# Attention runs 16 steps ahead of the feed-forward in place of 17, with one transposing transfer moved within its step

### What is the reference?

```python
x = x + xattn(layernorm(x), ctx, ctx, q_norm_w, k_norm_w, w_out)   # x: 32 x 128 x 512, ctx: 32 x 128 x 128
x = x + ffn(layernorm(x), gate_w, up_w, down_w)
# xattn: RMS norms, rotary turn, 16 query heads on 4 key heads of 32, causal softmax, product with w_out.T
# ffn:   mx(silu(mx(x) @ mx(gate_w).T) * (mx(x) @ mx(up_w).T)) @ mx(down_w).T, inner size 2048
# mx:    blocks of 32 values, each scaled by max_abs / 448 and rounded to float8_e4m3fn
```

### What was edited?

`LEAD` is 16 in place of 17 and `EARLY` 23 in place of 24. The transfer of `xp` is issued one step earlier with respect to its attention unit, which is in the step that writes `xp`, and it is the last item of that step in the SP list. Because `kc = c + LEAD`, all once-a-tile work of attention moves by one step against the feed-forward units: work of `tile_live(p)` was in steps with `c % 4 == (p - 1) % 4` and is now in those with `c % 4 == p % 4`.

```diff
-LEAD = 17
-EARLY = 24
+LEAD = 16
+EARLY = 23
 GROUP = 8
...
-                if tile_live(15):
-                    ge(sp, xql_ready, b + kc - 15 + 4)
-                    sp.sem_inc(sp_waited, 1)
-                    ge(sp, u_ready, b + kc - 15 - 4)
-                    sp.sem_inc(sp_waited, 1)
-                    sp.dma_start_transpose(xq[((kc - 15) // 4) % 2], xp.rearrange("p w n -> p (w n)")
-                                           ).then_inc(xq_in[((kc - 15) // 4) % 2], 16)
-
                 if ffn_live(b, c - 1):
                     ge(sp, hlo_ready, b + c)
...
                     sp.dma_start_transpose(pt[kc % 2], pp.rearrange("p w n -> p (w n)")
                                            ).then_inc(pt_in[kc % 2], 16)
+
+                if tile_live(14):
+                    ge(sp, xql_ready, b + kc - 14 + 4)
+                    sp.sem_inc(sp_waited, 1)
+                    ge(sp, u_ready, b + kc - 14 - 4)
+                    sp.sem_inc(sp_waited, 1)
+                    sp.dma_start_transpose(xq[((kc - 14) // 4) % 2], xp.rearrange("p w n -> p (w n)")
+                                           ).then_inc(xq_in[((kc - 14) // 4) % 2], 16)
```

### What does the profiler show before the change?

How to read it: one execution, slowest core, us unless ns; L and a number is a source line. 1 busy time by engine, 2 the same in 40 slices (tenths; PEclk the granted TensorE clock), 3 DMA queues, 4 the chain that set the end, 5 groups by cost and what they waited for, 6 DMA issues and landing times.

```text
span 1385.1 us, 26127 instructions
## 1 busy us (share of the span) xinstructions
PE 1233.0 (89%) x7302; PEld 604.8 (44%) x7302; DVE 1112.8 (80%) x2190; ACT 760.6 (55%) x1593; POOL 1037.8 (75%) x966
## 2 busy tenths in 40 slices
PE   0345557999999999999999999999999999999997
PEld 0123333444444444444444444444444444444442
DVE  7988774888888888888888888888888888776553
ACT  1458875565566555555555555555556555553321
POOL 3659995887877877778887788877788888765552
PEclk9995667999999999999999999999999999999998
DMA  9726753666555665555655655655666666663322
GB/s 316 294 54 164 155 120 65 128 128 129 125 129 120 134 130 127 127 121 125 133 127 126 131 131 130 131 126 127 134 134 129 132 128 119 128 121 74 61 54 53
DMA packets 467286, 177.40 MB, mean 128 GB/s; under 512 B 431904, under 2 KB 436384, under 8 KB 466208
## 3 DMA queue, kind: packets, MB, share of 16 engines
q1 hardware_dynamic: 467232, 176.77, 57.8%
HBM read 55.05 MB, written 16.78 MB: 52 GB/s over the span
## 4 chain that ended last, share of the span: by engine, by line
POOL 31%; issue 20%; DVE 18%; PE 15%; ACT 9%; DMA 4%; SPq 2%; POOLq 1%; DVEq 1%; ACTq 0%
POOL area L821 8%; POOL area L836 5%; DVE area L977 3%; POOL area L847 3%; DVE area L975 3%; DMA area<-area 2%; POOL area L869 2%; POOL area L867 2%; POOL area L852 2%; POOL area L871 2%; DVE area L961 1%; DVE area L941 1%; DVE area L1066 1%; POOL area L826 1%; DVE area L969 1%
## 5 line engine op out<-in xcount | busy, mean ns | idle before, releaser
L686 ACT ACTIVATE bk_ht<-area 128x512 f32<-128x512 f32 x128 | 77.0, 602 | 293.1 <-POOL area L836 293.1
L821 POOL TENSOR_TENSOR area<-area 128x512 f32<-128x512 f32 x128 | 135.5, 1059 | 125.7 <-DVE area L977 125.6
L826 POOL TENSOR_TENSOR area<-area 128x512 f16<-128x512 f32 x128 | 148.1, 1157 | 99.6 <-ACT area L715 99.6
L626 PE MATMUL bk_acc<-down_t,area 128*128 128x512 f16 x512 | 195.3, 381 | 13.2 <-DVE area L969 6.9
L626 PE MATMUL bk_gate<-gate_t,area 128*128 128x512 f16 x512 | 195.0, 381 | 1.0 <-ACT down_t L785 0.7
L628 PE MATMUL bk_acc<-down_t,area 128*128 128x512 f16 x512 | 195.1, 381 | 0.0
L627 PE MATMUL bk_acc<-down_t,area 128*128 128x512 f16 x512 | 195.1, 381 | 0.0
L627 PE MATMUL bk_gate<-gate_t,area 128*128 128x512 f16 x512 | 194.8, 380 | 0.0
L628 PE MATMUL bk_gate<-gate_t,area 128*128 128x512 f16 x512 | 194.8, 380 | 0.0
L626 PE MATMUL bk_up<-up_t,area 128*128 128x512 f16 x512 | 194.0, 379 | 0.0
L627 PE MATMUL bk_up<-up_t,area 128*128 128x512 f16 x512 | 194.0, 379 | 0.0
(11 more groups left out here) (180 smaller groups left out, 2767.5 us busy)
## 6 DMA issues: line engine op xcount, KB each, us to landing
area<-in_x_dram SPq DMA_DIRECT2D x64, 256.0 KB, 3.0
area<-area SPq DMA_TRANSPOSE x576, 3.1
x_scratch<-area SPq DMA_DIRECT2D x32, 256.0 KB, 2.2
area<-x_scratch SPq DMA_DIRECT2D x32, 256.0 KB, 3.1
out_dram<-area SPq DMA_DIRECT2D x32, 256.0 KB, 2.2
gate_t<-in_L_ffn_gate_w_dram SPq DMA_DIRECT2D x4, 1024.0 KB, 10.2
up_t<-in_L_ffn_up_w_dram SPq DMA_DIRECT2D x1, 4096.0 KB, 17.4
down_t<-in_L_ffn_down_w_dram SPq DMA_DIRECT2D x1, 4096.0 KB, 18.9
```

The lines of the kernel that those rows point to most:

```text
L626: pe.matmul(dst, lhs_hi, rhs_hi, start=start, stop=False)
L821: nc.gpsimd.tensor_tensor(blocks(hd), blocks(yq[(c - 1) % 2]), spread(hm[(c - 1) % 2], NB), ALU.mult).then_inc(hd_ready, 1)
L826: nc.gpsimd.tensor_tensor(hdp[:, 1, :], hd, hdp[:, 0, :], ALU.subtract).then_inc(hlo_ready, 1)
```

### What were the times without the change?

| what | value |
|---|---|
| time, median of 3 | 1386.36 us |
| profiled execution: its own time, its span | 1387.01 us, 1385.1 us |
| busy: PE, DVE, POOL, ACT | 1233.0, 1112.8, 1037.8, 760.6 us |
| first gate product of a step with feed-forward (PE L626) | starts at 223.64 us |
| transposing transfers, from issue to landing | median 3.1 us |
| POOL L847 and L852, once a tile, near 213 us | 1.54 us each |

### What did the forecast say?

The prediction took POOL to bound setup and PE the loop. Setup -5, attention step +1.4 and L969 -3.5 made -7.1 us; with 1.3 us kept for stalls it forecast 1380.5 us, between 1374.5 and 1387.0.

### Did it help?

Faster: a run takes 1.2% less time than it did.

The changed kernel takes 1369.2 us (median of 4, 1368.23 to 1370.72) against 1385.93 us before (median of 4): ratio 0.9882, 95% interval 0.9868 to 0.9897.

What follows compares the result with a forecast made beforehand.

Steps and rivals of the forecast that it cites:

- In the loop PE bounds the kernel: 317.55 of 320 us.: Middle of the loop: PE is busy 317.55 of 320 us and so sets the time there.
- The gain from L969, taken as 3.5 us: Loop: PE loses 6.9 us in all at VectorE's L969, which frees bk_acc; most should go, 3.5 us taken.
- Setup 4.2 to 6.9 us shorter, 5 taken: Setup, where POOL is busy 36.71 of 40 us: one attention step less ends it 4.2 to 6.9 us earlier.
- 1.4 us given back for the attention step that moves: Loop: one step with attention, 9.07 us, replaces a feed-forward step without, 7.66 us, costing 1.4 us.
- 1.3 us for stalls on the later transfer: Loop: xp's later transfer has about one microsecond to spare before the gate product; 1.3 us kept for occasional stalls.
- The stall of 0.4 us that was feared in each tile: Strongest way to slower: late transfer stalls PE at the gate product in some 28 tiles, 11 us, ending at 1391; slower 0.13.

### Why was the prediction wrong?

The main cause of the measured outcome: the loop before was not bound by PE, but by a ring of dependences through POOL, ACT and VectorE that took 36.19 us a tile, and PE's own work takes 35.77. The change shifts the once-a-tile attention work by one step against the feed-forward steps. That took VectorE's residual sum of 0.74 us (L969) out of the stretch of the ring in which VectorE works without a pause, and PE bounds the loop since: 71.53 us in place of 72.40 for each two tiles, 9.8 us over steps 8 to 104. A reduction of 0.68 us added to the changed kernel where the residual sum had stood with respect to the tile brought the cycle back to 72.50 us and the time to 1382.07; two steps away from there, ahead of the step that holds most of VectorE's once-a-tile work, VectorE idles, and there it left both as they were, 71.53 and 1369.1. The second part of the gain is the setup (all that lies ahead of the first gate product of a feed-forward step), 6.3 us, and the third the first eight steps behind it, 2.2 us.

- **"In the loop PE bounds the kernel: 317.55 of 320 us."** This is the step that failed. A PE busy 99% of a stretch looked like the bound. The chain of waits had PE at 15% and POOL at 31%, and through one tile of the loop it ran from POOL's L821 to the same line 36.19 us later without PE. Had the change only moved work among the engines' idle times, a true PE bound would have left the loop as it was.
- **The gain from L969, taken as 3.5 us: mis-sized, and with the wrong mechanism.** The forecast took the 6.9 us that PE idled there as all there was and half of it as the gain; the loop gave 9.8 us. Two things hid the size. The idle time misses part of each wait, as a matmul's record lasts 0.38 us and the next one starts 0.216 us on, so 0.16 us of each wait count as busy: at the wait that ends at 719.43 us the profile has 0.31 us idle, and the step is 8.77 us long in place of 8.29. Over the loop that was 0.44 us a tile. And the wait was a symptom. With the residual sum 1.4 us earlier in the kernel before, the time stayed (1386.81 us), and PE waited for another sum of VectorE instead, 6.2 us in 22 waits. With 2 us of other VectorE work, the next tile's statistics, taken out of the same busy run, the cycle fell to 71.53 us at once. On the hidden part the Trainium skill, "TensorE: Matmul & The Clock Gate", "Single matmul latency" and "Back-to-back issue gap", has (398 + N)/2.4 ns for one matmul and N/2.4 + 2.5 ns as the isolated gap between two at the full clock, 379 and 216 ns for 512 columns; the trace agrees, with records of 379 ns and starts 216 ns apart.
- **Setup 4.2 to 6.9 us shorter, 5 taken: right in direction and range.** It was 6.27 us. With LEAD and EARLY changed alone the first gate product came at 216.93 us, so the two constants give it. Whether POOL's work or the spacing of the steps set the amount wasn't tried.
- **Not foreseen: 2.2 us in the first eight steps.** The start times of the steps divide them. In the kernel before, the third step was 10.67 us long in place of 8.29, with an idle time of 1.8 us for a score sum of VectorE (L941); in the changed one it was the fourth, 9.64 us, with 0.7 us for the same sum: 1.0 us less. The first wait for the residual sum, 0.65 us in the seventh step, is gone. And the loop starts at a low clock (a granted share of 0.52 from 224 to 228 us before, and of 0.68 from 218 to 222 us after): ten products before and seven after lie about 0.43 us apart in place of 0.216, which is 0.5 us. Why the score sum came less late isn't shown.
- **1.4 us given back for the attention step that moves: 0.53 measured.** Of the last 23 steps two have more attention work than before, one 0.23 us (8.30 in place of 8.07) and one 0.30 us (8.07 in place of 7.77); the rest of their 0.64 us lies in the first of them. The forecast took an average step, 9.07 against 7.66 us, with a quarter of a tile's products with w_out in it; but those are done once a tile, and as many of them lie behind the first gate product in both kernels.
- **1.3 us for stalls on the later transfer: near in sum, by luck.** Steps 96 to 104 took 72.88 us in place of 71.53, but only 0.56 of these 1.35 us are a wait for the transfer; the other 0.79 belong to a step that ends with a wait for VectorE. The stall of 0.4 us that was feared in each tile came in one. The transfers have next to nothing to spare: one issued 3.85 us ahead of its gate product (1069.69 and 1073.54 us) was in time, and the next one took so long that the product came 4.4 us behind its issue (1105.49 and 1109.86), after 0.4 us of idle PE. With the transfer in its old place of the list PE waited up to 4.7 us at a time and the kernel took 1442.84 us.

### What carries over to other kernels?

An engine that is busy 99% of a loop can still follow a ring of the others: compare the period of the loop with the engine's own work, and follow the chain of waits through one period, before taking its idle time as the prize. When a wait is removed, see whether it comes back elsewhere with the same total; if so, look for the run of instructions without idle time that makes the engine late, and move work out of it to where the same engine waits for another. Moving a stage by one step against another can do this without any added work, but each transfer between the two then has one step less.

### What did the runs show of the hardware?

- A VectorE sum with two operands from the same memory as POOL's took 1.44 us in place of 0.74 when it ran beside two POOL products, of 128x512 and then 128x640, and the second of these 2.00 us in place of 1.55; where it ran beside the first alone, it took 0.74 us, and that product 1.58 us in place of 1.05; a one-operand reduction at the same place took 0.68 us and left the products at 1.05 and 1.55. The Trainium skill, "SBUF — State Buffer", "Who interferes with whom", says that VectorE with two SBUF inputs contends with GpSimd instructions that read SBUF, and that a reduction on trn2 never does; both runs agree.
- PE's clock fell after an idle time of 3.76 us. The stretches around it, in the run with LEAD and EARLY alone:

```profile
713.00:717.00 4.00, 0.42 (x2) 0.00 (x0) 3.69 (x10) 2.67 (x6) 3.49 (x4) 1.00 0.98 237
717.00:721.00 4.00, 3.82 (x12) 1.54 (x13) 3.05 (x5) 2.18 (x6) 2.05 (x3) 0.65 0.68 132
721.00:722.00 1.00, 1.00 (x5) 0.37 (x4) 0.00 (x0) 0.46 (x1) 0.44 (x1) 0.69 0.09 14
722.00:740.00 18.00, 18.00 (x113) 8.69 (x111) 12.90 (x25) 9.03 (x21) 14.32 (x12) 1.00 0.58 123
```

The granted clock was still full during the idle stretch, and a mixture of the full 2.4 GHz and the low 1.2 GHz once PE was at work again; 12 products were started in the second stretch, from 717.18 us on, where nearly 18 fit at 0.216 us each. Seven products in a row start about 0.43 us apart. So such a wait cost PE more than its length: the step that ends with it took 12.21 us in place of 8.29, and the step that begins with the slow products 9.99 us in place of 8.29.
